# Transposed embeddings with the group index innermost, in a DLRM tower on one core

## The chip, the cores and the metric

The kernel runs on one core of a Trainium2 chip. The metric is the time of one execution on the device in microseconds (us). The kernel before was run three times; the median is the number that counts.

## The reference

For each of 2048 samples, 26 rows of 128 floats are looked up in 26 tables, one row from each. With the sample's dense vector that makes 27 vectors of 128. All 351 dot products of pairs of them, together with the dense vector (twice), go through a three-layer perceptron.

```python
combined = jnp.concatenate([dense_features[:, None, :], sparse_features], axis=1)  # (2048, 27, 128)
interactions = jnp.einsum('bnd,bmd->bnm', combined, combined)
interactions_flat = interactions[:, _TRIU_I, _TRIU_J]
z = jnp.concatenate([dense_features, interactions_flat], axis=1)
...
h = jnp.concatenate([z, r_dense_features], axis=1)
h = jnp.maximum(h @ W_top1 + b_top1, 0.0)
h = jnp.maximum(h @ W_top2 + b_top2, 0.0)
y = h @ W_top3
```

Everything is float32.

## The kernel before

**Tiles and units.** The 2048 samples are 16 tiles of 128; two tiles (j = 0, 1) make a unit, and there are 8 units. `all_units` writes out the first and the last unit and loops over the six between them in pairs, with q = 0 or 1 for the half of `E` that a unit uses. All order is written by hand: each engine has its own program, with waits on semaphores.

**Two ways of looking up.** 19 of the tables are gathered: GpSimd issues one indirect DMA per table and tile (L412, 38 per unit), which brings 128 rows with the samples on the partitions into `rows[:, j, n, :]`. TensorE transposes four of these blocks at a time (one bankful, `turn`, L875) into the PSUM bank `turned`, and ScalarE copies the bankful to `E` (`turn_out`, L593; the dense vector also goes to `dense_t`, L592). A tile has 5 bankfuls. `rows` is held once, so GpSimd may fill a bankful again only after its transpose (`turned_done`), and a unit only after VectorE has placed its indices (`place_ids`, L756, after the second batch of products of the unit ahead). The other 7 tables, of 1000 or 1250 rows, stay on the chip as a high and a low part. VectorE makes one-hot columns (L729), TensorE multiplies them with both parts (`lookup`, L859 and L860), and ScalarE copies the result to `E` (`lookup_out`, L581). These results come out transposed, with the 128 dimensions on the partitions.

**The tile of embeddings.** `E[:, q, j, :]` holds for each partition (dimension) 4096 floats: 32 groups g of 4 samples s with 32 slots n each, of which 27 are vectors and 5 are pads that VectorE sets to zero (`zero_pads`, L735). The order before is g, s, n with n innermost. The views that write it (`e_out`, L324, and L580) are turned to the order of the PSUM banks, p, n, s, g; so ScalarE reads a bank in order and writes with g innermost, 128 floats (512 bytes) apart.

**The products.** For each group, TensorE multiplies the group's 4 x 32 columns (123 of them as weights) with its 4 x 27 columns that are vectors (L904). Of the result only the blocks on the diagonal count: a sample with itself. Eight groups make a batch in one of two PSUM buffers, `dots`; a tile has 4 batches. ScalarE reads the even batches (L658) and VectorE the odd ones (L817), and both write to `prods`. A call of the matmul in float32 shows as two records in the trace, so 512 calls make 1024 records.

```python
at = (batch * BATCH_GROUPS + x) * P
four = E[:, q, j, at : at + P]
```

**The perceptron.** SyncE stores `prods` to memory and loads the pairs back in another order. For a unit this is done while the next unit is under way; TensorE runs its first layer (L926, L939) and second layer (L976) between the products of the next unit's two tiles. TensorE's order in a unit is: transposes of tile 0 with lookups between them, products of tile 0, the two layers of the unit ahead, transposes of tile 1 with lookups, products of tile 1. After the last unit there is a tail: products, store, load, both layers (L957 in place of L939) once for each tile, and the scores. In the prologue the tables are loaded through a staging view of `E[:, 1]`, split (L603, L771), and the first unit's lookups run.

Of the kernel before, what the change touches and what calls it, by code (L numbers as in the profile page):

```python
# [44 lines left out]
P = 128  # L45
FEATURES = 26
VECTORS = FEATURES + 1
# [17 lines left out]
SLOT = 32  # L65
SAMPLES_PER_GROUP = P // SLOT
GROUPS = P // SAMPLES_PER_GROUP
UNIT_GROUPS = TILES_PER_UNIT * GROUPS
BATCH_GROUPS = 8
# [52 lines left out]
def dlrm_tower(nc, dense, ids, one_hot_ids, tables, w1, w2, mlp_columns, out):  # L122
# [24 lines left out]
    with ctx:  # L147

        def sb(name, shape, dt=F32):
            return ctx.enter_context(nc.sbuf_tensor(name, shape, dt))  # L150
# [11 lines left out]
        E = sb("E", [P, 2, TILES_PER_UNIT, P * SLOT])  # L162
# [101 lines left out]
        def is_unit(u, which):  # L264
            return isinstance(u, int) and u == which
# [5 lines left out]
        def lookup_use(u, k):  # L271

            if is_unit(u, 0):
                return k
            if is_unit(u, 1) and k in early:
                return ONE_HOT_TABLES + k
            if k in late:
                return uses_before(u) + (k - late.start)
            return uses_before(u - 1) + (len(late) + k + HIDDEN * (k >= 1) + (k >= 2))
# [41 lines left out]

        def e_out(q, j, n0, n):

            v = E[:, q, j, :].rearrange("p (g s n) -> p n s g", n=SLOT, s=SAMPLES_PER_GROUP)  # L324
            return v[:, n0 : n0 + n, :, :]

        def ahead(engine, count):
# [5 lines left out]
        def wait(engine, semaphore, count):  # L333

            if not (isinstance(count, int) and count == 0):
                engine.wait_ge(semaphore, count)
# [237 lines left out]
        def _(act):  # L574
            def lookup_out(u, bank, q, k):

                act.wait_ge(one_hot_used, u * total_chunks + first_chunk[k] + chunks_of[k])
                n = TRANSPOSED + k
                for j in range(TILES_PER_UNIT):
                    dst = E[:, q, j, :].rearrange("p (g s n) -> p n s g", n=SLOT, s=SAMPLES_PER_GROUP)  # L580
                    last = nc.scalar.copy(  # L581
                        dst[:, n, :, :], bank[:, j * P : (j + 1) * P].rearrange("p (s g) -> p s g", g=GROUPS)
                    )
                last.then_inc(acc_read, 1)

            def turn_out(u, q, j, g):

                act.wait_ge(turned_done[j][g], u + 1)
                bank = (j * BANKFULS + g) % 2
                src = turned[bank][:, :, :].rearrange("p n (s g) -> p n s g", g=GROUPS)  # L590
                if g == 0:
                    nc.scalar.copy(dense_t[:, q, :, j, :], src[:, 0, :, :])  # L592
                nc.scalar.copy(e_out(q, j, g * PER_BANK, PER_BANK), src).then_inc(turned_read[bank], 1)  # L593

            def prologue_out(k):
                lookup_out(0, acc[k % 2], 0, k)
                if 1 <= k <= BANKFULS:
                    turn_out(0, 0, 0, k - 1)

            for k in range(ONE_HOT_TABLES):  # L600
                act.wait_ge(table_landed[k], 16)
                r, c, c0 = rows_of[k], chunks_of[k], first_chunk[k]
# [34 lines left out]
            def unit(u, q):  # L637
                for j in range(TILES_PER_UNIT):
                    for kind, x in tile_steps(u, j):
                        if kind == "turn":  # L640
                            turn_out(u, q, j, x)
                        elif kind == "scores":
                            score_out(
                                u * ACC_MLP, scores_bank(u - 1), (u - 1) * TILES_PER_UNIT, TILES_PER_UNIT
                            )
                        else:
                            to, k = x
                            lookup_out(to, lookup_bank(to, k), q if to is u else 1 - q, k)
# [70 lines left out]
        def _(dve):  # L719
# [13 lines left out]

            def zero_pads(q):
                nc.vector.memset(  # L735
                    E[:, q, :, :].rearrange("p j (x n) -> p (j x) n", n=SLOT)[:, :, VECTORS:SLOT], 0.0
                ).then_inc(pads_zeroed, 1)

            def make_scores(mlps, read, tile):
# [17 lines left out]

            nc.vector.memset(ones[:], 1.0).then_inc(ones_ready, 1)
            zero_pads(0)
            dve.wait_ge(iota_done, len(chunk_kinds))  # L760
            for kind, chunks in enumerate(chunk_kinds):
# [4 lines left out]
            for k in range(ONE_HOT_TABLES):  # L766
                r, c, c0 = rows_of[k], chunks_of[k], first_chunk[k]
# [18 lines left out]
            def unit(u, q):  # L786
                for j in range(TILES_PER_UNIT):
# [46 lines left out]
                    if j == 0 and is_unit(u, 0):  # L834

                        dve.wait_ge(lo_done, ONE_HOT_TABLES)
                        zero_pads(1)
                        nc.vector.tensor_tensor(
                            w1_dense[:], w1_dense_parts[:, 0, :], w1_dense_parts[:, 1, :], ALU.add
                        ).then_inc(w1_ready, 1)  # L840
# [8 lines left out]
        def _(pe):  # L849
# [38 lines left out]
            def dot_products(u, q, j):  # L888


                if j == 0:
                    pe.wait_ge(acc_read, lookup_use(u, ONE_HOT_TABLES - 1) + 1)
                    pe.wait_ge(pads_zeroed, 1 if is_unit(u, 0) else 2)
                for b in range(2):
                    i = (j + 1) * BANKFULS
                    pe.wait_ge(turned_read[b], u * BANKFULS + (i + 1 - b) // 2)
                for batch in range(BATCHES):
                    b = batch % 2

                    wait(pe, dots_read[b], u * READS + (j * BATCHES + batch) // 2)  # L900
                    for x in range(BATCH_GROUPS):
                        at = (batch * BATCH_GROUPS + x) * P
                        four = E[:, q, j, at : at + P]
                        last = nc.tensor.matmul(  # L904
                            dots[b][: P - SLOT + VECTORS, x, : SAMPLES_PER_GROUP * VECTORS].rearrange(
                                "p (s m) -> p s m", m=VECTORS
                            ),
                            four[:, : P - SLOT + VECTORS],
                            four.rearrange("p (s m) -> p s m", m=SLOT)[:, :, :VECTORS],
                            start=True, stop=True,  # L910
                        )
                    last.then_inc(dots_done[b], 1)
# [78 lines left out]
            def unit(u, q):  # L991
                for j in range(TILES_PER_UNIT):
                    for kind, x in tile_steps(u, j):
                        if kind == "turn":
                            turn(u, j, x)
                        elif kind == "scores":
                            sum_scores(u, scores_bank(u - 1), range(TILES_PER_UNIT))
                        else:
                            to, k = x
                            lookup(to, lookup_use(to, k), lookup_bank(to, k), k)  # L1000
                    dot_products(u, q, j)
                    if not is_unit(u, 0) and j == 0:
                        first_layer(
                            unit_use(u - 1), lambda i: mlp_bank(u - 1, i),
                            dense_t[:, 1 - q, :, :, :].rearrange("p s j g -> p (s j g)"),
                            split_pairs(u - 1), UNIT, lambda i: turns_between(u, i),
                        )
                    if not is_unit(u, 0):
                        second_layer(
                            unit_use(u - 1), lambda i: mlp_bank(u - 1, i), slice(0, UNIT),  # L1010
                            [i for i in hidden_steps(u, j) if i >= H1_CHUNKS], lambda i: turns_between(u, i),
                        )
# [61 lines left out]
```

## Time and profile before

| | |
|---|---|
| median of 3 runs | 443.8 us (442.31 to 445.79) |
| span of the profiled execution, first to last instruction | 443.1 us |
| TensorE, matmuls busy | 374.1 us, 84% |
| GpSimd busy | 297.9 us, 67% |
| VectorE busy | 240.3 us, 54% |
| ScalarE busy | 224.7 us, 51% |
| mean granted clock of TensorE | 0.949 |

The page of the profile gives no time of the execution beside its span; the median of the runs is 0.7 us above the span. A busy share is time in which an engine worked on an instruction; an idle engine costs something only when others wait for it. PE is TensorE's matmul, PEld its weight load, DVE VectorE, ACT ScalarE, POOL GpSimd, SP SyncE.

### The profile page before, as it was taken

What the parts mean: (1) busy time and instruction counts of PE and PEld (TensorE: products, weight loads), DVE (VectorE), ACT (ScalarE), POOL (GpSimd) and SP (SyncE); (2) the same over time, 40 slices, a digit from 0 to 9 for tenths busy, and PEclk for the clock granted to TensorE, in tenths of its full rate; (3) what the DMA queues carried; (4) which work ended last, traced back from release to release, by engine and by line L of the source; (5) the groups of instructions that cost most, each with busy time, mean ns of one, the idle gap of its engine ahead of it and who ended that gap; (6) DMA issues with size and microseconds to landing.
All of it is one profiled execution on the core that took longest, in us unless ns stands there. A gap on an engine that the chain in (4) does not pass through costs nothing.

```text
span 443.1 us, 8507 instructions
## 1 busy us (share of the span) xinstructions
PE 374.1 (84%) x2820; PEld 356.4 (80%) x2820; DVE 240.3 (54%) x636; ACT 224.7 (51%) x417; POOL 297.9 (67%) x314
## 2 busy tenths in 40 slices
PE   0576379999997999889988999899979997895966
PEld 0566379999996999889978999799978997895866
DVE  1666468687558454935493746655493549130300
ACT  1155147555665546653754566455656365462511
POOL 6777707777777777777777777777777777773000
PEclk9998769999999999999998999899999999897986
DMA  7443901343234323441335122532343133541020
GB/s 174 159 158 137 274 19 50 103 123 115 67 102 122 122 63 102 117 125 50 110 85 156 54 92 74 139 99 64 101 121 115 56 109 94 161 101 46 10 42 1
DMA packets 46797, 44.43 MB, mean 100 GB/s; under 512 B 32029, under 2 KB 37876, under 8 KB 46776
## 3 DMA queue, kind: packets, MB, share of 16 engines
q1 hardware_dynamic: 36952, 24.12, 19.2%
q0 software_dynamic: 9824, 20.04, 16.2%
q8 instruction: 12, 0.20, 0.2%
q14 instruction: 9, 0.07, 0.0%
HBM read 38.15 MB, written 5.98 MB: 100 GB/s over the span
## 4 chain that ended last, share of the span: by engine, by line
POOL 40%; PE 22%; issue 17%; DMA 15%; DVE 4%; SPq 1%; ACT 1%; POOLq 0%; DVEq 0%
POOL rows L412 40%; DMA E<-table_in 9%; PE dots L904 9%; PE acc L859 4%; DMA rows<-table_in,idx 4%; PE acc L860 4%; DVE prods L817 3%; PE turned L875 2%; PE acc L957 1%; DMA products_scratch<-prods 1%; DVE one_hot L729 1%; PE acc L976 1%; DMA pairs_t<-products_scratch 1%; PE acc L926 0%; SPq L363 0%
## 5 line engine op out<-in xcount | busy, mean ns | idle before, releaser
L412 POOL DMA_INDIRECT rows<-table_in,idx x304 | 295.5, 972 | 106.1 <-issue 104.8
L859 PE MATMUL acc<-one_hot,table_hi 125*128 125x256 f32 x464 | 130.8, 316 | 24.4 <-DVE one_hot L729 24.0
L904 PE MATMUL dots<-E 128*123 128x108 f32 x1024 | 122.0, 279 | 17.3 <-issue 9.6
L904 PEld LDWEIGHTS dots<-E 128*123 128x123 f32 x1024 | 117.8, 194 | 21.2 <-issue 10.6
L817 DVE COPY prods<-dots 27x216 f32<-27x216 f32 x126 | 66.9, 531 | 117.5 <-PE dots L904 116.0
L860 PE MATMUL acc<-one_hot,table_lo 125*128 125x256 f32 x464 | 123.0, 296 | 0.0
L859 PEld LDWEIGHTS acc<-one_hot,table_hi 125*128 125x128 f32 x464 | 95.3, 205 | 30.3 <-issue 13.1
L593 ACT COPY E<-turned 128x512 f32<-128x512 f32 x80 | 84.1, 1109 | 23.1 <-PE turned L875 23.0
L860 PEld LDWEIGHTS acc<-one_hot,table_lo 125*128 125x128 f32 x464 | 95.8, 206 | 0.0
L658 ACT COPY prods<-dots 27x216 f32<-27x216 f32 x128 | 67.2, 525 | 51.5 <-PE dots L904 50.3
L729 DVE TENSOR_SCALAR one_hot<-ids_spread_early,row_number 125x256 fp32r<-125x256 int32 x256 | 81.1, 387 | 3.6 <-PE acc L860 3.1
L729 DVE TENSOR_SCALAR one_hot<-ids_spread_late,row_number 125x256 fp32r<-125x256 int32 x208 | 65.1, 385 | 0.5
L875 PE MATMUL turned<-identity,rows 128*128 128x128 f32 x320 | 47.5, 283 | 19.6 <-DMA rows<-table_in,idx 19.6
L875 PEld LDWEIGHTS turned<-identity,rows 128*128 128x128 f32 x320 | 37.9, 147 | 22.7 <-DMA rows<-table_in,idx 16.2
L581 ACT COPY E<-acc 128x128 f32<-128x128 f32 x112 | 34.0, 406 | 40.8 <-PE acc L860 40.1
L620 ACT ACTIVATE h<-acc,columns 128x256 f32<-128x256 f32 (+1 forms) x36 | 16.2, 450 | 40.0 <-PE acc L939 27.4
L976 PE MATMUL acc<-h,w_sb 128*128 128x256 f32 (+1 forms) x144 | 30.5, 366 | 0.0
L745 DVE TENSOR_SCALAR scores<-h,columns 128x256 f32<-128x256 f32 (+1 forms) x9 | 3.4, 379 | 48.1 <-ACT h L629 48.1
L939 PE MATMUL acc<-pairs_hi,w_pair_hi 117*128 117x256 f32 x84 | 28.9, 344 | 0.0
L976 PEld LDWEIGHTS acc<-h,w_sb 128*128 128x128 f32 x144 | 25.6, 201 | 2.5
L939 PE MATMUL acc<-pairs_hi,w_pair_lo 117*128 117x256 f32 x84 | 23.7, 282 | 0.0
L939 PE MATMUL acc<-pairs_lo,w_pair_hi 117*128 117x256 f32 x84 | 23.7, 282 | 0.0
(35 smaller groups left out, 167.2 us busy)
## 6 DMA issues: line engine op xcount, KB each, us to landing
products_scratch<-prods SPq DMA_DIRECT2D x28, 182.2 KB
rows<-table_in,idx POOLq DMA_INDIRECT x304, 2.5
ids_spread_early<-one_hot_ids_in SPq DMA_DIRECT2D x9, 512.0 KB
ids_spread_late<-one_hot_ids_in SPq DMA_DIRECT2D x8, 384.0 KB, 4.6
E<-table_in SPq DMA_DIRECT2D x6, 500.0 KB
pairs_t<-products_scratch SPq DMA_DIRECT2D x14, 117.0 KB
rows<-dense_in SPq DMA_DIRECT2D x8, 128.0 KB, 2.4
pairs_t<-products_scratch SPq DMA_DIRECT2D x7, 104.0 KB
```

The source lines that it names most:

```text
L412: pool.indirect_dma_start(out=rows[:, j, n, :], out_offset=None, in_=tables[f], in_offset=bass.IndirectOffsetOnAxis(ap=idx[:, q, col : col ...
L581: last = nc.scalar.copy(dst[:, n, :, :], bank[:, j * P : (j + 1) * P].rearrange("p (s g) -> p s g", g=GROUPS))
L593: nc.scalar.copy(e_out(q, j, g * PER_BANK, PER_BANK), src).then_inc(turned_read[bank], 1)
L658: last = nc.scalar.copy(dst, src)
L729: nc.vector.tensor_scalar(one_hot[:r, i % ONE_HOT_RING, :], ids_here, row_number[:r, kind, c : c + 1], None, ALU.is_equal,).then_inc(one_h ...
L817: last = nc.vector.tensor_copy(dst, src)
L859: nc.tensor.matmul(bank[:, :UNIT], table_hi[:r, i, :], hot, start=(i == c0), stop=False)
L860: nc.tensor.matmul(bank[:, :UNIT], table_lo[:r, i, :], hot, start=False, stop=(i == c0 + chunks_of[k] - 1)).then_inc(one_hot_used, 1)
L875: last = nc.tensor.transpose(turned[i % 2][:, n, :], rows[:, j, g * PER_BANK + n, :], identity[:])
L904: last = nc.tensor.matmul(dots[b][: P - SLOT + VECTORS, x, : SAMPLES_PER_GROUP * VECTORS].rearrange("p (s m) -> p s m", m=VECTORS), four[: ...
L939: last = nc.tensor.matmul(bank, w[:PAIR_ROWS, c, outs], x[:PAIR_ROWS, c, :], start=False, stop=(c == PAIR_CHUNKS - 1 and x is pairs_lo),)
L976: last = nc.tensor.matmul(bank, w2_sb[:, c, outs], h1[:, c, cols], start=(c == 0), stop=(c == H1_CHUNKS - 1))
```

## The change

`E` is ordered s, n, g with g innermost: the four views, of the writers, of the pads and of the products, follow. ScalarE now writes runs of 32 neighbouring floats, and the columns of a group, both the weights and those that stream, lie 32 floats (128 bytes) apart. The pads of a sample, 5 slots of 32 groups, become one run of 160 floats. No instruction, wait or transfer is added or dropped.

```diff
         def e_out(q, j, n0, n):
-            v = E[:, q, j, :].rearrange("p (g s n) -> p n s g", n=SLOT, s=SAMPLES_PER_GROUP)
+            v = E[:, q, j, :].rearrange("p (s n g) -> p n s g", n=SLOT, s=SAMPLES_PER_GROUP)
             return v[:, n0 : n0 + n, :, :]
...
                 for j in range(TILES_PER_UNIT):
-                    dst = E[:, q, j, :].rearrange("p (g s n) -> p n s g", n=SLOT, s=SAMPLES_PER_GROUP)
+                    dst = E[:, q, j, :].rearrange("p (s n g) -> p n s g", n=SLOT, s=SAMPLES_PER_GROUP)
...
             def zero_pads(q):
                 nc.vector.memset(
-                    E[:, q, :, :].rearrange("p j (x n) -> p (j x) n", n=SLOT)[:, :, VECTORS:SLOT], 0.0
+                    E[:, q, :, :].rearrange("p j (s x) -> p (j s) x", s=SAMPLES_PER_GROUP)[:, :, VECTORS * GROUPS :], 0.0
                 ).then_inc(pads_zeroed, 1)
...
                     for x in range(BATCH_GROUPS):
-                        at = (batch * BATCH_GROUPS + x) * P
-                        four = E[:, q, j, at : at + P]
+                        at = batch * BATCH_GROUPS + x
+                        four = E[:, q, j, :].rearrange("p (c g) -> p g c", g=GROUPS)[:, at, :]
```

## Rows read from the trace of the kernel before

**Rows 1.** The page: span, and busy time by engine.
```profile
span 443.1 us, 8507 instructions
PE 374.1 (84%) x2820; PEld 356.4 (80%) x2820; DVE 240.3 (54%) x636; ACT 224.7 (51%) x417; POOL 297.9 (67%) x314
```

**Rows 2.** The page: the chain that ended last, by engine.
```profile
POOL 40%; PE 22%; issue 17%; DMA 15%; DVE 4%; SPq 1%; ACT 1%; POOLq 0%; DVEq 0%
```

**Rows 3.** Line 412 alone: duration min/median/max in ns, and the idle time before.
```profile
L412 POOL DMA_INDIRECT rows<-table_in,idx x304: 940/944/2346, 2.8 to 402.1; - x152
...
  issue: 104.8, 303
```

**Rows 4.** Timeline, 53 to 69 us: start us, us, what, [idle before].
```profile
53.44 0.94 POOL L412 DMA_INDIRECT rows<-table_in,idx  x1 [0.30 <-issue]
...
66.18 0.19 DVE L756 COPY idx<-ids_all 128x52 int32<-128x52 int32 x1
...
67.14 0.94 POOL L412 DMA_INDIRECT rows<-table_in,idx  x1 [12.76 <-issue]
...
68.38 0.94 POOL L412 DMA_INDIRECT rows<-table_in,idx  x1 [0.30 <-issue]
```

**Rows 5.** Waits of TensorE: us in total, times, longest.
```profile
PE turned L875 <- DMA rows<-table_in,idx: 19.6, 11, 3.0
...
PE dots L904 <- ACT prods L658: 6.8, 14, 0.5
...
PE dots L904 <- DVE prods L817: 0.8, 2, 0.6
```

**Rows 6.** Busy time of each engine in the stretch 152 to 198 us.
```profile
152.00:198.00 46.00, 42.45 (x343) 40.57 (x342) 27.99 (x78) 25.97 (x49) 34.90 (x37) 1.00 0.36 101
```

**Rows 7.** Timeline, the beginning of the tail.
```profile
402.12 0.94 POOL L412 DMA_INDIRECT rows<-table_in,idx  x1 [0.30 <-issue]
...
404.59 1.11 PE L875 MATMUL turned<-identity,rows 128*128 128x128 f32 x4 [2.52 <-DMA rows<-table_in,idx]
405.74 1.01 ACT L593 COPY E<-turned 128x512 f32<-128x512 f32 x1 [3.16 <-PE turned L875]
...
406.85 7.80 PE L904 MATMUL dots<-E 128*123 128x108 f32 x48 [1.15 <-issue]
410.50 2.13 ACT L658 COPY prods<-dots 27x216 f32<-27x216 f32 x4 [3.75 <-PE dots L904]
```

**Rows 8.** Groups by form: busy us, mean ns of one, idle before by releaser.
```profile
L593 ACT COPY E<-turned 128x512 f32<-128x512 f32 x80 | 84.1, 1109 | 23.1 <-PE turned L875 23.0
...
L581 ACT COPY E<-acc 128x128 f32<-128x128 f32 x112 | 34.0, 406 | 40.8 <-PE acc L860 40.1
...
L592 ACT COPY dense_t<-turned 128x128 f32<-128x128 f32 x16 | 4.3, 268 | 1.0 <-PE turned L875 0.9
...
L735 DVE MEMSET E<- 128x1280 f32 x2 | 2.2, 1125 | 0.6 <-issue 0.6
```

**Rows 9.** Groups by form: ScalarE's contiguous casts in SBUF.
```profile
L603 ACT CAST table_hi<-E 125x1024 fp32r<-125x1024 f32 x6 | 6.3, 1046 | 24.3 <-DMA E<-table_in 24.3
...
L609 ACT CAST w_pair_hi<-prods 117x1536 fp32r<-117x1536 f32 x1 | 1.5, 1471 | 9.7 <-DMA columns<-mlp_columns_in 9.7
```

**Rows 10.** Timeline, the end of the prologue.
```profile
56.93 0.59 ACT L581 COPY E<-acc 128x128 f32<-128x128 f32 x2
...
57.62 8.02 PE L904 MATMUL dots<-E 128*123 128x108 f32 x48 [7.23 <-issue]
```

**Rows 11.** Timeline, two batches of products in the middle.
```profile
196.04 3.54 PEld L904 LDWEIGHTS dots<-E 128*123 128x123 f32 x32 [0.66 <-ACT prods L658]
196.04 3.71 PE L904 MATMUL dots<-E 128*123 128x108 f32 x32 [0.48 <-ACT prods L658]
```

**Rows 12.** The chain in order of time: products first, in the middle, last.
```profile
57.62 6.31 PE dots L904 x32
...
145.25 3.44 PE dots L904 x32
...
406.85 5.80 PE dots L904 x32
```

**Rows 13.** Stretches of first and last products; the granted clock is third from last.
```profile
56.00:69.00 13.00, 10.81 (x73) 10.67 (x74) 7.96 (x20) 6.03 (x13) 1.56 (x2) 0.73 0.03 10
...
406.80:416.90 10.10, 9.79 (x65) 9.45 (x66) 2.13 (x5) 4.21 (x9) 0.00 (x0) 0.78 0.01 2
```

## The prediction

> **What bounds the kernel now.** I read the page from the top: the busy shares first. No engine is full over the span: TensorE 84%, GpSimd 67%, ScalarE 51% [rows 1]. The chain that ended last puts 40% on GpSimd's gathers at L412 and only 1% on ScalarE [rows 2], so I went to line 412. Its 304 gathers have a median of 944 ns and stand idle 104.8 us in 303 gaps [rows 3]. One gap is 12.76 us, ahead of the gather at 67.14; the ones around it are 0.30 us [rows 4]. That leaves 92 us for 302 gaps, 0.30 each: from 67.14 to the last gather at 402.12 GpSimd never waits for another engine, and a unit of 38 gathers costs (402.12 - 67.14) / 265 x 38 = 48.0 us. The period of the middle of the kernel is GpSimd's.
>
> TensorE follows close behind. Its waits show 19.6 us in 11 waits for gathered rows and 7.6 us (6.8 + 0.8) for a score bank that ScalarE or VectorE has not read yet [rows 5]. In the stretch from 152 to 198 it is busy 42.45 of 46 us and ScalarE 25.97 [rows 6]. So a unit has about 2.5 + 1.0 = 3.5 us of slack on TensorE and some 20 us on ScalarE. Ahead of 67 us lies the prologue, which ends when VectorE places the next indices at 66.18 [rows 4]; behind 402 us lies the tail, in which last rows land, are transposed, copied by ScalarE and multiplied [rows 7].
>
> **The change, part by part.**
>
> ScalarE's writes. L593 writes 512 floats, each 512 bytes from the last, in 1109 ns; L581 writes 128 in 406 ns; L592 writes 128 floats from the same bank in runs of 32 in 268 ns [rows 8]. The contiguous casts L603 (1024 floats, 1046 ns) and L609 (1536, 1471) give 425 / 512 = 0.83 ns per float [rows 9]. With runs of 32, L581 should take 268 and L593 268 + 384 x 0.83 = 587. Saved: 80 x 0.52 + 112 x 0.14 = 57 us of ScalarE. Nearly all of it lies beside other work: ScalarE has 20 us free per unit, GpSimd waits for none of its copies, and TensorE's waits name it only for the score banks, whose copies (L658) do not change. Two pieces are on the path: the copy at 405.74, which the last products wait for (about 0.4 to 0.5 us) [rows 7], and the last lookup copies at 56.93, ahead of the first products (two overlapping copies in 0.59, perhaps 0.2 less) [rows 10]. Together 0.6 us.
>
> VectorE's two memsets of the pads write the same 1280 floats in longer runs; they take 1.1 us each [rows 8] and nothing waits for the difference. No instruction is added or dropped, no wait is moved, and no DMA changes.
>
> TensorE's reads. Line 904 has 1024 matmul records, two for each of 512 calls. While the clock is at its 2.4 GHz level, 32 weight loads take 3.54 us, the last of them 0.19: (3.54 - 0.19) / 31 = 108 ns from one to the next [rows 11], and the chain has 3.44 / 32 = 108 [rows 12]. That is 0.88 ns for each of the 123 weight columns. Both operands, the 123 columns and the 108 that stream past, are adjacent floats now (with a gap after 27); after the change every one is 128 bytes from the next. No row of this trace shows TensorE reading so, and I bound it. At the low end nothing is added: the columns are read apart as fast as together (a gain is excluded, since no row is faster with a hop than without). At the high end the nearest rows hold: when ScalarE writes floats apart, L593 pays (1109 - 587) / 512 = 1.02 ns more for each, L581 (406 - 268) / 128 = 1.08. At 1.02 a load of 123 columns grows by 125 ns. I take the side of the high end, since every row of this trace that hops on each float is about twice as slow, and ScalarE's contiguous 0.83 ns is nearly the pace of TensorE's columns; but I take one more step of 0.83 ns per column, not 1.02, as those rows also hold a read of PSUM. That is 102 ns more per record, 210 in place of 108. Streaming 108 columns at the same pace lies beside the next load, as now.
>
> The Trainium skill's page "SBUF — State Buffer" (section "Door 1: The DMA port swizzle") says that memory lines are 16 bytes, that at least two accesses must fall in one line for full bandwidth, and that each step to a new line is penalised. By that rule fp32 columns 128 bytes apart are penalised on every column, which speaks against the change; ScalarE's rows above agree with it for writes, and no run here has shown it for TensorE.
>
> The sum. 96 of the 1024 records run while the clock is low or rising (the first and last products: 32 in 6.31 and in 5.80 us, 197 and 181 ns each [rows 12]); there 210 ns adds about 96 x 0.02 = 2 us. The other 928 add 928 x 0.102 = 94.7. What hides it: the 19.6 us of waits for rows disappear, since GpSimd then runs ahead; and so do the 7.6 us of waits for score banks, as 16 products then last 3.4 us, while a bank is read in 2.1 [rows 7]. Left: 94.7 + 2 - 27.2 - 0.6 = 68.9. GpSimd starts a unit only after VectorE's index copy, which follows the second batch of products, but even then its 24 us for a tile fit into TensorE's unit of 48.0 + 128 x 0.102 - 3.5 = 57.6. The span goes from 443.1 to 512.0. The median of the runs shown is 443.8, 0.7 above the span; with that, 512.7.
>
> **The rivals.**
>
> First, the reads cost nothing: TensorE keeps its 108 ns. For it: at this pace a column is wanted only every 0.88 ns, and the port may answer a hop in that time; against it, ScalarE's hop costs more than that. Then only the 0.6 us on the path go, and the middle stays GpSimd's: 443.1 - 0.6 + 0.7 = 443.2, no change that can be told. The point from which this turns is the slack: 3.5 us over 128 records of a unit, 27 ns; up to about 135 ns per record the cost is hidden. ScalarE's 57 us would shorten the kernel only if GpSimd waited for ScalarE somewhere, and rows 3 and 4 leave no room for that.
>
> Second, a partial cost, 135 to 190 ns per record: each ns above the slack is 0.93 us, so 160 ns gives 443.1 + 928 x 0.052 - 27.2 - 0.6 + 0.7 = 464. The Trainium skill's page "Vector Engine (DVE) Microarchitecture Reference" (section 5.2, "Measured stream behaviour on trn2") has VectorE at 1.73 in place of 1.054 ns per column when one source hops on every element. By that ratio, an estimate, the record would take 177 ns and the kernel 480; no run here shows it, and VectorE reads no hopping source in this trace.
>
> Third, the full cost, and TensorE's clock falls with it. The clock read 0.73 in the stretch of the first products and 0.78 in that of the last, each after a wait [rows 7, 10, 13], and the first products took 6.3 us at the low level. Were the work after each of 14 slow stretches of products at half pace for 6.3 us, that adds 14 x 3.2 = 45: 557. Against it: there TensorE had stood idle, and here it would not.
>
> **How the numbers follow.** The full cost 0.55, no visible cost 0.34, a partial cost 0.06, the falling clock 0.05. The likeliest is 512.7. Its own range goes from 495 (0.083 us per record) to 534 (0.125 us). The range over all cases reaches down to the first rival, 441.5, and up to 538. About 1% is what a measurement of this kernel can tell from no change (the runs shown lie from 442.3 to 445.8). Slower by over 1%: 0.65, the full, partial and clock cases; within 1%: 0.32; faster by over 1%: 0.03, if some wait on ScalarE that the rows hide is on the path.
>
> **What would show it.** Right: L593 near 590 ns and L581 near 270; the weight loads of line 904 near 210 ns apart in the middle; TensorE's waits for rows gone, gaps of several us per unit at L412, TensorE in place of GpSimd at the head of the chain. Wrong: line 904 still at 108 ns apart and L412 without a gap after 67 us, which is the first rival; spacing between 135 and 190, the second; a granted clock under 0.9 in the middle, the third. If the copies of ScalarE keep their 1109 ns, the reading of their cost as the cost of the hop is wrong too.

## The result and the profile after

The changed kernel takes 521.9 us (median of 4 runs, 519.45 to 522.44), the kernel before 443.6 (4 runs): a ratio of 1.173, with a 95% interval of 1.168 to 1.179. The forecast was 512.7.

The page of the changed kernel, span, busy time by engine, and the chain that ended last by engine and by line:

```profile
span 520.0 us, 8507 instructions
...
PE 479.6 (92%) x2820; PEld 467.2 (90%) x2820; DVE 237.3 (46%) x636; ACT 178.8 (34%) x417; POOL 294.6 (57%) x314
...
PE 86%; DMA 10%; issue 2%; SPq 1%; ACT 1%; DVE 0%; DVEq 0%
PE dots L904 45%; PE acc L859 11%; PE acc L860 9%; DMA E<-table_in 8%; PE turned L875 6%; PE acc L939 6%; PE acc L976 5%; PE acc L926 3%; DMA products_scratch<-prods 1%; PE acc L957 1%; PE acc L988 0%; DMA pairs_t<-products_scratch 0%; SPq L363 0%; DVE table_lo L771 0%; SPq L359 0%
```

Against [rows 1, 2]: the same instructions, but TensorE is busy for 105.5 us more and has taken the place of GpSimd in the chain; GpSimd has left it altogether. ScalarE is busy for 46 us less, and its share of the chain was 1% and is 1%.

The groups by form of the changed kernel (busy us, mean ns of one, idle before by releaser):

```profile
L412 POOL DMA_INDIRECT rows<-table_in,idx x304 | 292.2, 961 | 162.5 <-issue 160.9 <-DMA idx<-ids_in 1.3 <-PE turned L875 0.3
L904 PE MATMUL dots<-E 128*123 128x108 f32 x1024 | 235.1, 404 | 8.1 <-issue 7.3 <-ACT E L581 0.8
L904 PEld LDWEIGHTS dots<-E 128*123 128x123 f32 x1024 | 232.0, 324 | 9.8 <-issue 8.8 <-ACT E L581 1.0
...
L875 PE MATMUL turned<-identity,rows 128*128 128x128 f32 x320 | 45.7, 276 | 0.0
...
L593 ACT COPY E<-turned 128x512 f32<-128x512 f32 x80 | 45.0, 591 | 2.2 <-PE turned L875 2.1
...
L581 ACT COPY E<-acc 128x128 f32<-128x128 f32 x112 | 24.3, 268 | 70.7 <-PE acc L860 70.7
```

ScalarE's copies fell to the sizes that the contiguous rows gave: 591 and 268 ns [rows 8]. The transposes of L875 wait for nothing any more, where they had waited 19.6 us for gathered rows [rows 5], and no score bank is waited for. Instead GpSimd stands idle for 162.5 us at L412 [rows 3]: it now runs ahead and waits.

The chain of the changed kernel in order of time, products alone (start us, us, what):

```profile
57.91 14.70 PE dots L904 x64
...
166.91 14.72 PE dots L904 x64
...
199.33 14.47 PE dots L904 x64
...
224.72 14.72 PE dots L904 x64
...
257.14 14.48 PE dots L904 x64
...
282.54 14.71 PE dots L904 x64
...
480.27 14.73 PE dots L904 x64
```

Where 32 records took 3.44 us in the middle [rows 12], 64 take 14.48: 226 ns each in place of 108. A unit lasts from 199.33 to 257.14, 57.8 us, where GpSimd had set 47.5: in the kernel before, four units lie between these two pieces of the chain.

```profile
145.25 3.44 PE dots L904 x32
...
335.38 3.44 PE dots L904 x32
```

The time adds up on TensorE. The row of line 904 of the kernel before, in the groups by form:

```profile
L904 PE MATMUL dots<-E 128*123 128x108 f32 x1024 | 122.0, 279 | 17.3 <-issue 9.6 <-ACT prods L658 6.8 <-DVE prods L817 0.8
```

Products: 235.1 - 122.0 = 113.1 us more. All idle time of TensorE: 520.0 - 479.6 = 40.4 in place of 443.1 - 374.1 = 69.0, so 28.6 less. All other matmuls: 244.5 in place of 252.1, 7.6 less. 113.1 - 28.6 - 7.6 = 76.9, the difference of the spans.

The 7.6 us have a likely source in the clock. The timeline of TensorE in the kernel before, around one of its waits for rows:

```profile
230.44 0.30 PE L859 MATMUL acc<-one_hot,table_hi 125*128 125x256 f32 x1
230.58 0.28 PE L860 MATMUL acc<-one_hot,table_lo 125*128 125x256 f32 x1
233.88 1.12 PE L875 MATMUL turned<-identity,rows 128*128 128x128 f32 x4 [3.02 <-DMA rows<-table_in,idx]
...
235.22 0.41 PE L859 MATMUL acc<-one_hot,table_hi 125*128 125x256 f32 x1
235.43 0.41 PE L860 MATMUL acc<-one_hot,table_lo 125*128 125x256 f32 x1
...
237.40 0.28 PE L860 MATMUL acc<-one_hot,table_lo 125*128 125x256 f32 x1
237.52 0.28 PE L859 MATMUL acc<-one_hot,table_hi 125*128 125x256 f32 x1
```

After 3.02 us without work the lookups come 0.21 us apart (235.22, 235.43), at the 1.2 GHz level; at 237.40 they are back at 0.12. Some 12 records lose 0.09 us each, about 1 us, and the kernel before has 11 waits for rows, the changed kernel none. Not every wait is followed by a lower clock: from 98.20 to 192.13 us, two units, the granted clock is 1.00, and the matmuls other than products take 28.7 us in each; in the next two units it is 0.96, and they take 30.0 and 29.9; in a unit of the changed kernel they take 28.4 to 28.6. So these two units hold about 3 of the 7.6 us. Where the rest lies was not followed.

The stretches of the changed kernel, of which the first holds the first products (length, busy time of PE, PEld, DVE, ACT, POOL, then the granted clock):

```profile
57.80:73.00 15.20, 15.09 (x69) 15.11 (x70) 7.29 (x19) 4.10 (x9) 3.50 (x4) 0.79 0.06 14
...
162.00:219.00 57.00, 57.00 (x343) 55.71 (x342) 27.45 (x77) 20.38 (x48) 35.16 (x38) 1.00 0.29 80
219.00:276.00 57.00, 57.00 (x346) 55.93 (x344) 27.42 (x77) 20.93 (x50) 35.46 (x38) 0.97 0.30 79
276.00:333.00 57.00, 57.00 (x345) 55.77 (x343) 27.28 (x76) 20.68 (x50) 35.02 (x38) 1.00 0.29 80
```

In the middle TensorE is never idle. The granted clock is at its 2.4 GHz level but for one short fall: it is 0.50, the 1.2 GHz level, from 228.5 to 231.5 us. TensorE had no idle time before this fall; it had been at the slow products since 224.70. These products, 64 in 14.72 us, took no longer than the same ones of the units around them (14.72 and 14.71).

### The profile page after: what moved, and what is told of

The parts are those of the page before. It is cut to its first block, busy times and chain, and to the rows that moved or that the text cites. A ratio compares the mean times of both kernels' runs of the same rounds, so it can differ in the third digit from the quotient of the medians.

```text
span 520.0 us, 8507 instructions
## 1 busy us (share of the span) xinstructions
PE 479.6 (92%) x2820; PEld 467.2 (90%) x2820; DVE 237.3 (46%) x636; ACT 178.8 (34%) x417; POOL 294.6 (57%) x314
## 3 DMA queue, kind: packets, MB, share of 16 engines
q1 hardware_dynamic: 36952, 24.12, 16.4%
## 4 chain that ended last, share of the span: by engine, by line
PE 86%; DMA 10%; issue 2%; SPq 1%; ACT 1%; DVE 0%; DVEq 0%
PE dots L904 45%; PE acc L859 11%; PE acc L860 9%; DMA E<-table_in 8%; PE turned L875 6%; PE acc L939 6%; PE acc L976 5%; PE acc L926 3%; DMA products_scratch<-prods 1%; PE acc L957 1%; PE acc L988 0%; DMA pairs_t<-products_scratch 0%; SPq L363 0%; DVE table_lo L771 0%; SPq L359 0%
## 5 line engine op out<-in xcount | busy, mean ns | idle before, releaser
L412 POOL DMA_INDIRECT rows<-table_in,idx x304 | 292.2, 961 | 162.5 <-issue 160.9
L904 PE MATMUL dots<-E 128*123 128x108 f32 x1024 | 235.1, 404 | 8.1 <-issue 7.3
L904 PEld LDWEIGHTS dots<-E 128*123 128x123 f32 x1024 | 232.0, 324 | 9.8 <-issue 8.8
L859 PE MATMUL acc<-one_hot,table_hi 125*128 125x256 f32 x464 | 128.9, 313 | 24.5 <-DVE one_hot L729 24.5
L860 PE MATMUL acc<-one_hot,table_lo 125*128 125x256 f32 x464 | 120.7, 291 | 0.0
L859 PEld LDWEIGHTS acc<-one_hot,table_hi 125*128 125x128 f32 x464 | 92.6, 200 | 29.6 <-issue 13.5
L860 PEld LDWEIGHTS acc<-one_hot,table_lo 125*128 125x128 f32 x464 | 93.4, 201 | 0.0
L729 DVE TENSOR_SCALAR one_hot<-ids_spread_early,row_number 125x256 fp32r<-125x256 int32 x256 | 79.1, 381 | 0.2
L581 ACT COPY E<-acc 128x128 f32<-128x128 f32 x112 | 24.3, 268 | 70.7 <-PE acc L860 70.7
L593 ACT COPY E<-turned 128x512 f32<-128x512 f32 x80 | 45.0, 591 | 2.2 <-PE turned L875 2.1
L875 PE MATMUL turned<-identity,rows 128*128 128x128 f32 x320 | 45.7, 276 | 0.0
L875 PEld LDWEIGHTS turned<-identity,rows 128*128 128x128 f32 x320 | 38.6, 146 | 0.8
L620 ACT ACTIVATE h<-acc,columns 128x256 f32<-128x256 f32 (+1 forms) x36 | 16.2, 450 | 54.6 <-PE acc L939 42.7
L976 PE MATMUL acc<-h,w_sb 128*128 128x256 f32 (+1 forms) x144 | 29.9, 360 | 0.0
L745 DVE TENSOR_SCALAR scores<-h,columns 128x256 f32<-128x256 f32 (+1 forms) x9 | 3.4, 375 | 47.5 <-ACT h L629 47.5
## 6 DMA issues: line engine op xcount, KB each, us to landing
ids_spread_early<-one_hot_ids_in SPq DMA_DIRECT2D x9, 512.0 KB, 3.8
```

Of the source, the lines that this page charges most:

```text
L412: pool.indirect_dma_start(out=rows[:, j, n, :], out_offset=None, in_=tables[f], in_offset=bass.IndirectOffsetOnAxis(ap=idx[:, q, col : col ...
L581: last = nc.scalar.copy(dst[:, n, :, :], bank[:, j * P : (j + 1) * P].rearrange("p (s g) -> p s g", g=GROUPS))
L729: nc.vector.tensor_scalar(one_hot[:r, i % ONE_HOT_RING, :], ids_here, row_number[:r, kind, c : c + 1], None, ALU.is_equal,).then_inc(one_h ...
L859: nc.tensor.matmul(bank[:, :UNIT], table_hi[:r, i, :], hot, start=(i == c0), stop=False)
L860: nc.tensor.matmul(bank[:, :UNIT], table_lo[:r, i, :], hot, start=False, stop=(i == c0 + chunks_of[k] - 1)).then_inc(one_hot_used, 1)
L875: last = nc.tensor.transpose(turned[i % 2][:, n, :], rows[:, j, g * PER_BANK + n, :], identity[:])
```

## The experiments

**Which operand pays.** In one kernel the four batches of a tile read their operands in four ways.

```diff
-                        four = E[:, q, j, :].rearrange("p (c g) -> p g c", g=GROUPS)[:, at, :]
+                        near = E[:, q, j, at * P : (at + 1) * P]
+                        apart = E[:, q, j, :].rearrange("p (c g) -> p g c", g=GROUPS)[:, at, :]
...
+                        if batch == 1:
+                            last = nc.tensor.matmul(
...
+                                apart[:, : P - SLOT + VECTORS],
+                                near.rearrange("p (s m) -> p s m", m=SLOT)[:, :, :VECTORS],
```

Batch 0 (L906) takes both operands from `near`, batch 1 (L915) the weights from `apart`, batch 2 (L924) the streamed columns, batch 3 (L933) both.

> The four batches of a tile read their operands in four ways: both together, the weights 128 bytes apart, the streamed columns 128 bytes apart, both apart (where they are read together the values are not those of the reference). My theory: each column that hops costs one more step, on either operand, and the two reads lie beside each other, so the spacing of the records in the middle is near 108 ns, 226 ns (123 columns at 1.84 ns), 199 ns (108 columns at 1.84) and 226 ns. Rival A: only the weight load pays for the hop: 108, 226, 108, 226. Rival B: only the streamed columns pay: 108, 108, 226, 226. Rival C: both use one port and add up: 108, about 171, about 163, 226.

The chain of this kernel, one tile of the middle:

```profile
238.69 1.71 PE dots L906 x16
240.40 3.36 PE dots L915 x16
243.76 2.94 PE dots L924 x16
246.69 3.58 PE dots L933 x16
```

Divided by 16: 107, 210, 184 and 224 ns. Either operand alone pays: the weights 210 / 123 = 1.71 ns per column, the streamed columns 184 / 108 = 1.70. That is one pace for both, and about twice ScalarE's 0.83 ns [rows 9]. The two lie beside each other, so together they cost the longer of the two and 14 ns more. My theory was 16 ns too high for the weights alone and 15 for the streamed columns alone; rivals A and B each miss one batch by 75 ns or more, and C misses the weights by 39.

The Trainium skill's page "TensorE: Matmul & The Clock Gate" (section "LDWEIGHTS (loading the stationary operand)") puts a weight load at the number of its columns over 1.2, in ns; for 123 columns that is an estimate of 103. The 107 of neighbouring columns are near it; for columns 128 bytes apart the measured 210 decides.

**How far apart.** Both operands are read with columns 8, 16, 32 and 64 bytes apart.

```diff
-                        four = E[:, q, j, :].rearrange("p (c g) -> p g c", g=GROUPS)[:, at, :]
+                        if batch == 0:
+                            four = E[:, q, j, : P * 2].rearrange("p (c g) -> p g c", g=2)[:, x % 2, :]
...
```

Batch 0 (L905) steps by 2 floats, and in the same manner batch 1 (L915) by 4, batch 2 (L925) by 8, batch 3 (L935) by 16.

> Both operands of the products are read with columns 8, 16, 32 and 64 bytes apart in the four batches of a tile (the values read are not those of the reference). Theory of lines of 16 bytes: two columns still share a line at 8 bytes, so 108 ns there, and 226 ns at 16, 32 and 64 bytes alike. Rival, neighbours only: any column that does not follow the last one directly pays, so 226 ns at all four. Rival, distance: the cost grows with the hop, so 16 and 32 bytes lie clearly under 226.

The chain of this kernel, one tile of the middle:

```profile
244.76 1.80 PE dots L905 x16
246.57 3.69 PE dots L915 x16
250.26 3.68 PE dots L925 x16
253.94 3.43 PE dots L935 x16
```

113, 231, 230 and 214 ns. Between 8 and 16 bytes the price jumps to its full size; both rivals fall. The columns need not be neighbours: at 8 bytes every second float is skipped, at a cost of 6 ns. The rule of the Trainium skill's page "SBUF — State Buffer" (section "Door 1: The DMA port swizzle"), two accesses in a line of 16 bytes, agrees with this step. Why 64 bytes cost 16 ns less than 16 or 32 stays open.

**Each half of the change alone.** First ScalarE's half, with products on neighbouring floats:

```diff
-                        at = batch * BATCH_GROUPS + x
-                        four = E[:, q, j, :].rearrange("p (c g) -> p g c", g=GROUPS)[:, at, :]
+                        at = (batch * BATCH_GROUPS + x) * P
+                        four = E[:, q, j, at : at + P]
```

> The half of the change on ScalarE alone: it writes runs of 32 floats, and TensorE reads 128 neighbouring floats for each group (not the right ones). My theory, the reads alone cost the time: line 904 back at 108 ns, L593 stays near 590 ns, GpSimd bounds the middle again, and the time is that of before less at most 1 us, 442 to 444 us. Rival: ScalarE's 57 us were worth something by themselves, under 439 us. Rival: the writes in runs cost others something, over 448 us.

It took 442.8 us against 443.4, a ratio of 0.998 (0.994 to 1.001). Its groups by form:

```profile
L412 POOL DMA_INDIRECT rows<-table_in,idx x304 | 296.0, 974 | 105.9 <-issue 104.4 <-DMA idx<-ids_in 1.5
L904 PE MATMUL dots<-E 128*123 128x108 f32 x1024 | 125.5, 284 | 14.9 <-issue 7.2 <-ACT prods L658 6.5 <-DVE prods L817 1.1
...
L593 ACT COPY E<-turned 128x512 f32<-128x512 f32 x80 | 45.1, 591 | 22.9 <-PE turned L875 22.8
```

ScalarE has its whole saving, and GpSimd's idle time is what it was (104.4 us, 104.8 in [rows 3]): in the middle nobody waited for those copies. The 0.6 us that the prediction put on the path is too little to be told here. Then TensorE's half, the kernel before with the products of the changed one:

```diff
-                        at = (batch * BATCH_GROUPS + x) * P
-                        four = E[:, q, j, at : at + P]
+                        at = batch * BATCH_GROUPS + x
+                        four = E[:, q, j, :].rearrange("p (c g) -> p g c", g=GROUPS)[:, at, :]
```

> The half of the change on TensorE alone: ScalarE writes floats 512 bytes apart as before, and TensorE reads columns 128 bytes apart (not the right ones). My theory: line 904 at 226 ns, TensorE bounds the middle, and ScalarE's slower copies stay beside it but for a few that TensorE waits for: 521 to 526 us. Rival: ScalarE's saving was worth its 57 us or a part of it in the changed kernel, so without it the time goes over 535 us. Rival: the two halves disturb each other, and alone this one costs less, under 510 us.

521.9 us, the ratio 1.179 (1.175 to 1.182). Its groups by form:

```profile
L904 PE MATMUL dots<-E 128*123 128x108 f32 x1024 | 235.1, 404 | 9.0 <-issue 9.0
...
L593 ACT COPY E<-turned 128x512 f32<-128x512 f32 x80 | 84.8, 1118 | 1.3 <-PE turned L875 1.3
```

The reads alone give the whole time of the changed kernel, and ScalarE's slow copies cost nothing there either: it waits for TensorE in both.

**How much is hidden.** Only some batches of a tile read their columns apart.

```diff
-                        four = E[:, q, j, :].rearrange("p (c g) -> p g c", g=GROUPS)[:, at, :]
+                        four = E[:, q, j, at * P : (at + 1) * P]
+                        if batch == 1:
+                            four = E[:, q, j, :].rearrange("p (c g) -> p g c", g=GROUPS)[:, at, :]
```

In the second run the condition is `batch % 2 == 1`.

> As the changed kernel, but only one batch in four of the products reads its columns 128 bytes apart; the other three read neighbouring floats (not the right ones). A unit of the changed kernel lasts 57.8 us on TensorE, of which 128 records x 0.118 us = 15.1 are the hops; so TensorE needs 42.7 us without them, and GpSimd 47.5. My theory, a slack of 4.8 us per unit: 32 records x 0.118 = 3.8 us are hidden, and the time stays within 442 to 447 us. Rival, the 3.5 us of the prediction: about 2 us longer than the kernel before. Rival, no cover: 256 records x 0.118 = 30 us, 474.

> As the run with one batch, but two of four batches read their columns 128 bytes apart. My theory: 42.7 + 64 x 0.118 = 50.3 us per unit on TensorE, 2.8 over GpSimd's 47.5, over some 7 units about 20 us, 461 to 467. Rival, a slack of 3.5 us: 4.1 us per unit, about 472. Rival, no cover: 512 x 0.118 = 60 us, 504.

One batch: 447.5 us, ratio 1.010 (1.004 to 1.016), half a microsecond over the range of my theory. Two: 480.1, ratio 1.082 (1.076 to 1.089), 13 over it. Neither comes near 474 or 504, so part of the cost is hidden. Both the theory and its rival counted the hops of 7 units only. The eighth unit's slow records, 32 and 64 of them at 0.118 us, add up to 3.8 and 7.6 us if nothing hides them. With them the theory stands at about 448 and 471 and the rival with 3.5 us at about 450 and 480, so the first run lies nearer to the theory and the second fits the rival. The waits of TensorE in the run with two batches:

```profile
PE acc L859 <- DVE one_hot L729: 24.7, 7, 13.6
PE dots L906 <- issue: 8.4, 2, 7.7
PE dots L906 <- DVE prods L817: 8.3, 16, 0.6
```

and its stretches, each one unit long (length, busy time of PE, PEld, DVE, ACT, POOL, then the granted clock):

```profile
188.03:240.10 52.07, 51.05 (x351) 49.95 (x350) 28.82 (x78) 20.95 (x50) 36.10 (x39) 0.97 0.33 91
240.10:293.35 53.25, 52.24 (x350) 50.41 (x350) 28.33 (x78) 20.94 (x50) 36.55 (x40) 0.97 0.31 88
```

A unit takes 52 to 53 us, not 50.3. In the run with one batch a unit takes 48.5 us, not 42.7 + 3.8 = 46.5. In both, about 1.0 us of each unit is idle: a wait of about 0.5 us in each tile is still there (8.3 us in 16 in either run), because after a slow batch a fast one follows, and its successor finds the slow batch's bank not yet read. The 42.7 us were taken from the changed kernel, which has no such waits. Nor does it take four slow batches to end them: in the run of the operands, whose first batch is fast and the other three slow, TensorE waits for no score bank. In the two units shown above, the granted clock is below 1.00 besides.

As in the sum for the changed kernel, with two batches the products take 58.9 us more than before, the idle time is 20.2 us less and the other matmuls 1.3: 37.4, the difference of the spans (480.5 and 443.1). With one batch it is 27.8 - 21.8 - 3.1 = 2.9 (446.0 and 443.1). So the idle time that goes is about the 19.6 us of waits for rows, and the waits for score banks stay.

**An order that serves both.** The step between 8 and 16 bytes suggests a third order, 16 x s x n x 2: two groups innermost. `NEAR` is 2; ScalarE's copies and the pads follow.

```diff
-            v = E[:, q, j, :].rearrange("p (s n g) -> p n s g", n=SLOT, s=SAMPLES_PER_GROUP)
+            v = E[:, q, j, :].rearrange("p (h s n g) -> p n s h g", n=SLOT, s=SAMPLES_PER_GROUP, g=NEAR)
...
-                        four = E[:, q, j, :].rearrange("p (c g) -> p g c", g=GROUPS)[:, at, :]
+                        four = E[:, q, j, :].rearrange("p (h c g) -> p h g c", c=P, g=NEAR)[:, at // NEAR, at % NEAR, :]
```

> A third order, 16 x s x n x 2 with two groups innermost: ScalarE writes pairs of floats, 8 bytes, and TensorE reads its columns 8 bytes apart, so that two neighbours share 16 bytes on both sides. My theory: both engines keep nearly the full pace, line 904 near 113 ns, L593 near 590 ns and L581 near 270; GpSimd bounds the middle, so the time is 442 to 444 us, below the kernel before by at most 1 us. Rival: a pair is not a run for ScalarE, L593 stays between 800 and 1109 ns, same time. Rival: ScalarE's saved 57 us show after all, under 439 us.

443.0 us, ratio 1.000 (0.997 to 1.003). Its chain in the middle:

```profile
193.84 3.63 PE dots L907 x32
```

and its groups by form, the lines a few numbers further down:

```profile
L594 ACT COPY E<-turned 128x512 f32<-128x512 f32 x80 | 47.5, 625 | 22.7 <-PE turned L878 22.7
L581 ACT COPY E<-acc 128x128 f32<-128x128 f32 x112 | 24.7, 275 | 68.5 <-PE acc L863 68.5
```

Line 907 runs at 113 ns per record, and ScalarE keeps nearly all of its saving (625 and 275 ns). It is as fast as the kernel before and not faster, because GpSimd sets the middle. None of the kernels tried beats the one before by more than a measurement can tell.

## Why the prediction was right, and where it was off

- *GpSimd bounds the middle, so ScalarE's saving is worth about nothing.* Shown: with that half alone the ratio is 0.998, and L593 and L581 came out at 591 and 268 ns for the 587 and 268 worked out. ScalarE's busy time fell by 46 us and not by 57: the sum took each copy at its mean time, and copies of L581 overlap [rows 10] (its busy time went from 34.0 to 24.3 us).
- *Each column that hops costs one more step of 0.83 ns, 210 ns per record.* The mechanism was right: both operands pay about 1.7 ns per column. That the 210 is met so closely by the weights alone is in part luck: the step of 0.83 ns was ScalarE's, and no row tied TensorE to it. The term was too small. It priced the weight load alone, which measured 210 by itself, and took the streamed columns as lying beside it at no cost; both together are 224 to 226. That is 928 x 0.016 = 15 of the 16.4 us that the products cost beyond the forecast (113.1 for 94.7 + 2). The count of 96 slow-clock records was too high as well: of the first 48 and the last 48 only 32 each took 181 to 197 ns [rows 12], and the third 16 of each, in 1.7 and 2.0 us, were at a granted clock of 1.00. Priced like the others they would have added 32 x 0.082 = 2.6 us to the forecast.
- *Products at the low clock cost little more.* Right, and less than that: the first 64 records took 14.70 us, with a granted clock of 0.50 for the first 3.7 us, and the 64 of a later tile take 14.47 to 14.73.
- *The waits for rows (19.6 us) and for score banks (7.6) go.* Right in the changed kernel, where neither has a row left. The runs with one and two slow batches show that the second of them stays where a fast batch follows a slow one.
- *What hides the cost, 27.2 us and the 0.6 on the path.* The waits were sized well: idle time fell by 28.6 us. But TensorE's other matmuls took 7.6 us less besides, 36.2 in all, and the prediction put that term at nothing. In part it is the clock of the work behind the waits, as the two units at a granted clock of 0.96 show; the rest stays open.
- *The span.* 520.0 for 512.0: the product term 16.4 too small, the cover 8.4 too small. That the two misses point opposite ways, and the sum comes nearer than its first term, is luck. So it is with TensorE's unit, 57.8 us for the 57.6 worked out: its hops are 128 x 0.016 = 2.0 us more, the rest of it 1.8 us less. The median lay 1.9 us above the profiled span and not 0.7, which makes up the rest of the miss: the profiled execution itself took 521.8 us, 1.8 above its own span, and the 0.7 set the median beside the span of another execution.
- *The rivals.* No cost and partial cost are out, with 226 ns. The falling clock came once in the stretches shown and cost nothing: 1.00, 0.97 and 1.00, with one fall to 0.50 of about 3.4 us in the second, while slow products ran without idle time before them. The rival's price, half pace for the work that follows, did not come. In the run with two slow batches the stretches shown are at 0.97.

## What to carry to other kernels

An order of data that helps the writer can cost the reader more: price both sides, and first see which of them the stage waits for. Here 46 us of ScalarE's time bought nothing, and 113 us of TensorE's cost 77, because TensorE had little slack under GpSimd. Where two engines want different orders, look for one that gives both at least two floats in 16 bytes, as the third order did here.

## What the runs showed of the hardware

- TensorE's reads in float32 had nearly full pace at 8 bytes from column to column (113 ns per record, 107 for neighbours) and half of it from 16 bytes on (231, 230, 214, 226 at 16, 32, 64 and 128). The prediction had no row for that.
- At 128 bytes the products took the same time at the low clock and at the high one (14.70 us for the first 64, with a granted clock of 0.50 for 3.7 us, and 14.73 from 109.10 us on at 1.00), where neighbouring columns took 181 to 197 ns in the stretches with a low clock at their start and 108 at the high one [rows 12, 13].
- The granted clock fell to 0.50 once while TensorE worked without a gap at slow products (from 228.5 to 231.5 us of the changed kernel). An idle engine was not needed for it.
- A write in pairs of floats was enough for ScalarE: 625 ns for 512 floats, against 591 in runs of 32 and 1109 one by one [rows 8].
